# The masked expansion of q, moved from VectorE to GpSimd from the second tile on

### What is the reference?

```python
q = einsum('bsD,Ddh->bsdh', x, Wq) + bq          # 128 x 32 per row
k = einsum('bsD,Ddh->bsdh', x, Wk) + bk          # 128 per row
v = einsum('bsD,Ddh->bsdh', x, Wv) + bv
scores = einsum('bsdh,bse->bsde', q, k) / sqrt(128)
o = einsum('bsde,bse->bsd', softmax(scores), v)
x = layernorm(x + broadcast of o over the 32 heads)
x = layernorm(x + x @ base_W.T + base_b + lora of the routed experts (x))
```

### What does the change do?

GpSimd computes the product of QM with the mask into QE for all tiles but the first. The order in GpSimd's queue is: merge and km of tile a + 1, the copy of the row sums, expand(a + 1, 0), vm, expand(a + 1, 1), vm. VectorE keeps the first tile's two products. Shapes and semaphores of the product stay the same.

```diff
@@ GpSimd
+                def expand(a, hf):
+                    if a == 1 and hf == 0:
+                        g.wait_ge(s_c2.h, 32)
+                    g.wait_ge(s_qm.h, 2 * (a - 1) + 1 + hf)
+                    g.wait_ge(s_s.h, 8 * (a - 1) + 4 * hf + 4)
+                    s_qx.inc(g.tensor_tensor(
+                        QE[hf].rearrange("p (j d) -> p j d", j=16),
+                        QM[hf].unsqueeze(1).to_broadcast([128, 16, 128]),
+                        m["dmask"].rearrange("p (j d) -> p j d", j=16),
+                        ALU.mult))
...
                     spread_sx(a)
                     if a + 1 < T:
+                        expand(a + 1, 0)
                         vm(2 * a + 2)
+                        expand(a + 1, 1)
                         vm(2 * a + 3)
@@ VectorE
-                def expand(a, hf):
-                    if a == 0:
-                        own()
-                    else:
-                        v.wait_ge(s_qm.h, 2 * (a - 1) + 1 + hf)
-                    if a == 1 and hf == 0:
-                        v.wait_ge(s_c2.h, 32)
-                    if a >= 1:
-                        v.wait_ge(s_s.h, 8 * (a - 1) + 4 * hf + 4)
+                def expand_first(hf):
+                    own()
                     s_qx.inc(v.tensor_tensor(
...
-                        m["dmask" if a else "dmask0"].rearrange("p (j d) -> p j d", j=16),
+                        m["dmask0"].rearrange("p (j d) -> p j d", j=16),
                         ALU.mult))
...
                     if t >= 14:
-                        expand(0, t - 14)
+                        expand_first(t - 14)
...
                     if a + 1 < T:
                         bounds(a + 1)
-                    if a >= 1:
-                        expand(a, 1)
                     if a >= 2:
                         variance(a - 2)
...
                     extract(2 * a)
-                    if a + 1 < T:
-                        expand(a + 1, 0)
                     div(2 * a)
```

### What does the profiler show before the change?

The page is one execution under the profiler, slowest core; times in us unless marked ns, Lnnn a source line. Parts: engine busy times, 40 slices in busy tenths (PEclk is TensorE's granted clock), DMA queues, the critical chain, the costliest instruction groups (busy, mean ns, idle before and its releaser), DMA issues.

```text
span 1248.7 us, 27268 instructions; the slowest of 8 cores (1239.5 to 1248.7 us)
## 1 busy us (share of the span) xinstructions
PE 1178.3 (94%) x10215; PEld 898.4 (72%) x10236; DVE 803.2 (64%) x1108; ACT 443.8 (36%) x721; POOL 302.1 (24%) x446
## 2 busy tenths in 40 slices
PE   2899999999999999999998999989999989999996
PEld 1677878888888888776666666667789966555553
DVE  0800036959595955587788778877655535889994
ACT  0011111111111100377776767667611100446655
POOL 5100001112020120222422422323100012656661
PEclk9999999999999999999999999999999999999998
DMA  9999999999999994000400310400593065777985
GB/s 141 167 170 167 171 163 173 158 157 167 172 162 175 175 167 76 23 14 15 83 15 14 67 26 15 79 14 14 87 139 57 14 98 124 221 205 219 297 298 203
DMA packets 78897, 153.13 MB, mean 123 GB/s; under 512 B 9648, under 2 KB 36528, under 8 KB 78512
## 3 DMA queue, kind: packets, MB, share of 16 engines
q0 software_dynamic: 24192, 89.26, 45.9%
q1 hardware_dynamic: 54576, 62.12, 17.4%
HBM read 193.41 MB, written 47.19 MB: 193 GB/s over the span
## 4 chain that ended last, share of the span: by engine, by line
PE 46%; DMA 25%; DVE 15%; issue 9%; ACT 2%; POOL 2%; DVEq 0%; SPq 0%; ACTq 0%; another core or an unknown queue 0%; POOLq 0%
PE pF L645 27%; DMA wqs<-wq 14%; DVE wqk L1044 5%; PE pS L688 5%; DMA y<-yo 4%; DMA xT<-xt 3%; PE pF L820 3%; PE pF L640 2%; PE pS L704 2%; PE pN L720 2%; DVE wr L1018 2%; DVE sq L1182 2%; DMA w<-wt 1%; PE pM L841 1%; POOL row L538 1%
## 5 line engine op out<-in xcount | busy, mean ns | idle before, releaser
L645 PE MATMUL pF<-w,xT 128*128 128x256 bf16 x6656 | 774.6, 275 | 31.5 <-DVE w L1009 12.4
L645 PEld LDWEIGHTS pF<-w,xT 128*128 128x128 bf16 x6656 | 643.0, 99 | 152.5 <-issue 75.8
L915 ACT ACTIVATE p<-pS 128x1024 bf16<-128x1024 f32 x256 | 248.0, 1020 | 157.3 <-PE pS L704 156.9
L1044 DVE TENSOR_REDUCE wqk<-wqs 128x64 bf16<-128x2048 bf16 x64 | 144.0, 2281 | 168.3 <-DMA wqs<-wq 168.2
L895 ACT ACTIVATE za<-pF 128x256 bf16<-128x256 f32 x112 | 42.9, 383 | 359.7 <-PE pF L645 359.7
L538 POOL TENSOR_TENSOR row<-tm,row 128x512 bf16<-128x512 f32 x96 | 110.8, 1156 | 95.1 <-DVE tm L1347 86.0
L820 PE MATMUL pF<-w,xT 128*128 128x512 bf16 x512 | 126.3, 380 | 5.2 <-DMA w<-wt 5.0
L1018 DVE TENSOR_REDUCE wr<-w 128x64 bf16<-128x2048 bf16 x36 | 130.7, 3655 | 0.1
L57 POOL DMA_DIRECT2D wqs<-wq x64 | 33.9, 531 | 254.8 <-DVE wqk L1044 246.2
L820 PEld LDWEIGHTS pF<-w,xT 128*128 128x128 bf16 x512 | 49.9, 98 | 60.9 <-issue 6.7
L407 POOL DMA_DIRECT2D w<-wt x60 | 32.3, 557 | 207.8 <-PE pF L645 97.6
(11 more groups left out here) (139 smaller groups left out, 971.9 us busy)
## 6 DMA issues: line engine op xcount, KB each, us to landing
w<-wt POOLq DMA_DIRECT2D x64, 512.0 KB, 15.0
wqs<-wq POOLq DMA_DIRECT2D x64, 512.0 KB, 11.2
y<-y SPq DMA_DIRECT2D x80, 256.0 KB, 7.2
xT<-xt POOLq DMA_DIRECT2D x32, 512.0 KB, 79.6
y<-yo SPq DMA_DIRECT2D x48, 256.0 KB, 3.5
z<-za SPq DMA_DIRECT2D x112, 64.0 KB, 9.3
row<-z SPq DMA_DIRECT2D x16, 448.0 KB, 7.0
z<-zo SPq DMA_DIRECT2D x96, 64.0 KB, 1.5
```

Of the source, the lines that this page charges most:

```text
L645: ins = te.matmul(out[:, 0:HW], xT[:, t, c, :], W[SLOT[h]][:, c, :], start=(c == 0), stop=(kind == "z" and c == NCH - 1))
L915: s_ex.inc(sc.activation(PB[n % 3][:, x * 1024:x * 1024 + 1024], pS[x], AF.Exp, scale=SCALE_Q))
L1044: s_wqr.inc(v.reduce_sum(m["wqk"][:, at_q:at_q + 64], src, axis=AX.X))
```

### What were the times without the change?

| what | value |
|---|---|
| time, median of 3 runs | 1247.51 us |
| the profiled execution: time, span | 1250.25 us, 1248.7 us |
| busy: TensorE, VectorE, ScalarE, GpSimd | 94%, 64%, 36%, 24% of the span |
| QE product, L1102, on VectorE | 32 times, from 515.5 to 883.1 us |
| TensorE at L736 waited for VectorE L1203, from 516 to 905 us | 14.2 us in all, 8 times, longest 2.2 us |
| fold of o into xT, L1170, on VectorE | 16 times, 2292 / 2293 / 2473 ns (least, median, most) |
| squares of one half of xT, L1182, on VectorE | 32 times, 1225 / 1226 / 1227 ns |

### What did the forecast say?

TensorE was taken to bound the attention. About 41 us of VectorE's loss in 14 tiles, plus 9 us of slower clock less small slack, made about 48 us: 1295 us predicted, range 1230 to 1312.

### Faster or slower?

Run time went up by 3.4%.

| what | before | after |
|---|---|---|
| time, median | 1247.44 us (4 runs) | 1290.17 us (4 runs) |
| ratio of the runs, 95% interval | | 1.0343, 1.0329 to 1.0358 |
| span of the profiled execution | 1248.7 us | 1288.7 us |
| first to last fold of o into xT (the attention) | 549.0 to 909.5 us | 551.2 to 953.3 us |
| busy: TensorE, VectorE, ScalarE, GpSimd | 94, 64, 36, 24% | 93, 64, 34, 34% |

The kernel became 42.7 us slower. The attention grew from 360.5 to 402.1 us, by 41.6 us, where the span of the profiled execution grew by 40.0: the whole loss lies there.

The account below looks back on a forecast made before the run.

Parts of the forecast that it names:

- TensorE bounds the attention, and QE would be in time: Attention: TensorE runs matmuls in one fixed order, busy 47.76 of 48 us; GpSimd's product meets its deadline four steps later.
- The length of the product, 4.1 us, estimated from a 128- and a 512-column row: GpSimd's product: 0.44 us for 128 columns and 1.156 for 512 give 1.9 ns a column, 4.1 us for 2048.
- The two engines exclude each other for whole operations: Second product amid VectorE's squares: GpSimd may keep VectorE's fast products out for all of its 4.1 us.
- VectorE loses 4.1 and gains 1.2 before the turn: 2.9 us more in each of 14 tiles: Before the turn of e, in 14 tiles that have squares: 2.9 us more each, about 41 us.
- The slower clock, 9 us in the forecast: Six tiles that did not stall would begin to, about 1.6 us of slower clock each: 9 us less their small slack.
- The first product fills a gap in which VectorE awaits TensorE, so moving it changes nothing: First product of each tile, 1.22 us on VectorE: it fills a gap; only the second stands before the turn.
- The way to a faster kernel, GpSimd taking the port after the squares, about 1228 us: GpSimd finds no gap between the squares and VectorE keeps its gain: about 1228 us; chance of a faster kernel 0.12.

### Why was the prediction right in direction and size, and where its sum was not?

The forecast was 1295 us, slower, within 1230 to 1312; measured were 1290.17 us, 42.7 us more than the 1247.44 of before. The main cause is the one it named. GpSimd's second product of a tile lands in VectorE's squares, the two engines exclude each other for whole operations, and TensorE waits for the squares. It is shown by one wait in the code: with both products on GpSimd, and only the second held until the squares are done, the kernel took 1237.75 us, ratio 0.9914 to the kernel before, instead of 1.0343. And with all products kept on VectorE, and the second one done once more on GpSimd at that place, it took 1300.58 us, ratio 1.0418.

**TensorE bounds the attention, and QE would be in time (right).** TensorE's order is fixed and VectorE sets its waits; in the changed kernel TensorE waited for no product of GpSimd.

**The length of the product, 4.1 us, estimated from a 128- and a 512-column row (right).** It took 4.06 to 4.09 us undisturbed, 2.0 ns a column, against 1.22 us on VectorE.

**The two engines exclude each other for whole operations (right).** One 0.69 us sum took 4.37 us in 14 tiles; VectorE lost 3.68 us of the product's 4.1, and where the other 0.4 went was not followed. The Trainium skill says it in "SBUF — State Buffer", section "SBUF: two separate sides", for a VectorE operation with two SBUF inputs beside a GpSimd one that reads SBUF: the shared port pair is "an exclusive lock, not a bandwidth split", and whoever starts first has it for the whole instruction. The traces agree in both directions: the product waited about 1 us for a running square, and the next sum then waited for the product.

The forecast rested this on one fold that was 0.18 us longer beside a 0.44 us GpSimd operation. The kernel before has a plainer sign, in GpSimd's sums of QM, equal in size:

```profile
617.12 2.29 DVE L1170 TENSOR_TENSOR xT<-xT,qk 128x4096 bf16<-128x4096 bf16 x1 [0.17 <-DVE qk L1165]
617.40 2.30 POOL L496 TENSOR_TENSOR qm<-ql,tq 128x128 bf16<-128x128 bf16 x1 [0.21 <-POOL tq L492]
619.66 0.42 POOL L497 TENSOR_TENSOR qm<-qh,tq 128x128 bf16<-128x128 bf16 x1
```

The one that starts beside VectorE's fold is stamped 2.30 us and ends only 0.3 us after it; the other takes 0.42.

**"VectorE loses 4.1 and gains 1.2 before the turn: 2.9 us more in each of 14 tiles" (the step that failed).** It set the loss at the turn of e, on top of the waits there, and let the saving pay for part of it. But TensorE meets another wait first, at the variance matmul, which needs the squares. In the kernel before:

```profile
609.26 0.29 DVE L1198 TENSOR_TENSOR sr<-sr 128x256 bf16<-128x256 bf16 x1 [0.17 <-DVE sr L1194]
610.46 0.17 PE L747 MATMUL pM<-oneb,sr 128*128 128x1 bf16 x1
```

The last sum ends at 609.55, so the slack was about 0.9 us, and of the 3.68 us that VectorE loses the stall takes 2.85. The 1.2 us that VectorE saves ahead of the turn lie behind this stall and do not shorten it. What stands at the turn changes too. With the second product done on both engines the eight waits at the turn were 10.3 us on the profiled core instead of 14.2: 0.6 to 0.8 us in four tiles where the clock had just fallen and TensorE's own work took longer, 2.2 to 2.4 us in three where it had not, and 0.5 us in one without slab sums. With it on GpSimd alone, whether VectorE kept the first product or not, they were gone. So the saving was worth 10.3 us, and the waits at the turn vanished instead of growing by 2.9 us each. Waits rose by 39.9 - 14.2 = 25.7 us, not by 41.

**The slower clock, 9 us in the forecast (too small).** A tile of each kernel, by stretches from one variance matmul to the next (length, TensorE's busy time, ..., granted clock), first of the kernel before:

```profile
610.46:633.37 22.91, 22.67 (x222) 15.85 (x220) 16.66 (x28) 17.57 (x25) 9.64 (x17) 1.00 0.58 108
655.99:680.31 24.32, 22.74 (x223) 15.91 (x221) 19.89 (x30) 17.48 (x25) 6.53 (x12) 1.00 0.05 15
```

and of the changed kernel:

```profile
597.01:624.12 27.11, 24.25 (x221) 16.40 (x221) 18.07 (x26) 17.20 (x23) 16.28 (x15) 0.94 0.04 11
```

The same matmuls are 24.25 us of work instead of 22.67, 1.6 us more in each stalled tile. The forecast charged this to the six tiles that did not stall before and took the other eight to have it already. But the second row is one of those eight: it stalls 1.58 us and keeps its clock at 1.00. On this core only the four tiles that stalled 1.99 us or more had lost it. So the clock costs (14 - 4) times 1.6 us, about 16 us; TensorE's busy time over all fourteen tiles, 323.8 us before and 339.8 in the changed kernel, says the same. With the 25.7 us of waits that is 41.7, and the attention grew by 41.6. The forecast's sum of 48 came near because too much wait and too little clock made up for each other, which was luck. So was its 1.6 us a tile: it was read from 0.04 of 48 us for not quite two tiles, which is 1 us a tile, and fits because only one of the two had lost the clock.

**The first product fills a gap in which VectorE awaits TensorE, so moving it changes nothing (nearly right).** With it alone on GpSimd the kernel took 1243.53 us, ratio 0.9962. Waits went from 14.2 to 12.8 us, the longest from 2.2 to 1.8 us, and the granted clock in those tiles from 0.96 to 1.00; the clock is the larger part. In the kernel before, each of the four long stalls follows a spot between the earlier turn and the first square where VectorE starts its next operation about 0.36 us later than ahead of the four shorter stalls. With the first product on GpSimd none of the eight stalls has such a spot ahead of it. Why it goes was not found out.

**The way to a faster kernel, GpSimd taking the port after the squares, about 1228 us (right as a mechanism, too low by 10 us).** It did not happen by itself: the 0.1 us between two VectorE operations is enough for a waiting GpSimd operation. Made to happen by a semaphore, it gave 1237.75 us.

### What carries over to other kernels?

Before work moves from VectorE to GpSimd, list what VectorE runs while the longer operation lasts. Reductions, and work with an operand in PSUM, went on beside it here; bf16 operations with both operands in SBUF stood still until it ended. Then place it by a wait on the last of those. The price is not the work's length but the stall at the first wait of TensorE behind the held operation. A saving that lies after that wait does not shorten it; it can only shorten waits that come later. Add the slower clock only for stalls that a row shows to lower it.

### What did the runs show of the hardware?

- A GpSimd product that is held by a VectorE operation takes a gap of 0.1 us between two of them, in the changed kernel every time: 14 tiles of 14, with 3.7 us lost by an operation of 0.69 us. The time held is inside the stamped duration: 5.05 us for a product of 4.08, 4.37 for a sum of 0.69. So VectorE's busy share stayed at 64% though 30 products of 1.22 us had left it.
- The granted clock can fall after a stall of TensorE of 1.84 us, and the length of the stall does not decide it alone. In the kernel before, over all eight cores, none of 32 stalls up to 1.59 us lowered it, 12 of 24 between 1.84 and 1.99 us did, and all eight of about 2.2 us. But in the kernel with the second product held back, the same stall of 2.76 us lowered it on six cores and left it at 1.00 on two. Where it fell, the work of that tile took about 1.6 us more, and 2.8 us more in the one tile where it stayed low for 6.8 us.
